# Loading merged into the first attention, weights in pieces of 512 KB, and LoRA folded into its weight

**Profiler page.** One profiled execution on the slowest core, in us unless ns is written; L12 is line 12 of the kernel. 1 busy time (PEld: TensorE's weight loads), 2 busy tenths in 40 slices (PEclk: granted clock), 3 DMA queues, 4 the chain that ended last, 5 costly groups with the idle time before them and its releaser, 6 DMA issues. The chain is left out here.

```text
span 2637.3 us, 35116 instructions
## 1 busy us (share of the span) xinstructions
PE 2438.0 (92%) x11832; PEld 1972.2 (75%) x11832; DVE 1180.5 (45%) x2001; ACT 927.6 (35%) x2403; POOL 903.9 (34%) x687
## 2 busy tenths in 40 slices
PE   2999999999999989998999998768999999998999
PEld 1888888888888868886777776657777777776787
DVE  5223222222222344434443445667666676666422
ACT  3344444443443321114353343343333443334000
POOL 4132221322213167743232223015434444433442
PEclk9999999999999989998999999779999999999999
DMA  3021110211102033201000001011111110110111
GB/s 127 20 60 28 48 52 16 60 31 45 52 16 60 0 117 98 94 25 39 24 18 18 21 0 36 29 35 51 32 32 39 36 32 24 32 28 17 52 47 44
DMA packets 55355, 107.89 MB, mean 41 GB/s; under 512 B 7569, under 2 KB 12177, under 8 KB 55185
## 3 DMA queue, kind: packets, MB, share of 16 engines
q1 hardware_dynamic: 52288, 96.38, 12.4%
q0 software_dynamic: 3024, 11.01, 1.2%
HBM read 105.27 MB, written 2.10 MB: 41 GB/s over the span
## 5 line engine op out<-in xcount | busy, mean ns | idle before, releaser
L497 POOL TENSOR_TENSOR l_probs<-l_probs,l_recip 128x512 f32<-128x512 f32 (+1 forms) x160 | 194.0, 1213 | 764.1 <-DVE l_recip L817 450.7
L64 PE MATMUL ps<-l_wo_hi,l_heads_hi 128*128 128x512 f32 (+1 forms) x640 | 262.3, 410 | 29.5 <-DVE all_x L835 23.7
L64 PE MATMUL ps<-all_xn_hi,l_wq_hi 128*128 128x512 f32 (+1 forms) x640 | 260.9, 408 | 3.1 <-ACT l_q L658 3.1
L67 PE MATMUL ps<-all_xn_hi,l_wq_lo 128*128 128x512 f32 (+1 forms) x640 | 253.7, 396 | 0.0
L68 PE MATMUL ps<-all_xn_lo,l_wq_hi 128*128 128x512 f32 (+1 forms) x640 | 253.6, 396 | 0.0
L68 PE MATMUL ps<-l_wo_lo,l_heads_hi 128*128 128x512 f32 (+1 forms) x640 | 251.2, 393 | 0.0
L67 PE MATMUL ps<-l_wo_hi,l_heads_lo 128*128 128x512 f32 (+1 forms) x640 | 249.5, 390 | 0.0
L680 ACT ACTIVATE l_probs<-l_probs,l_neg_max 128x128 f32<-128x128 f32 x512 | 200.1, 394 | 119.9 <-DVE l_neg_max L805 65.4
L828 DVE TENSOR_TENSOR l_heads_lo<-ps,l_heads_hi 128x512 fp32r<-128x512 f32 (+1 forms) x160 | 110.0, 688 | 280.6 <-ACT l_heads_hi L694 279.2
L835 DVE TENSOR_TENSOR all_x<-all_x,ps 128x512 f32<-128x512 f32 x160 | 109.8, 686 | 268.7 <-PE ps L68 268.6
L694 ACT CAST l_heads_hi<-ps 128x512 fp32r<-128x512 f32 (+1 forms) x160 | 93.8, 586 | 299.8 <-PE ps L68 250.0
(11 more groups left out here) (307 smaller groups left out, 5676.8 us busy)
## 6 DMA issues: line engine op xcount, KB each, us to landing
l_stage<-in_l_wq SPq DMA_DIRECT2D x64, 256.0 KB, 2.6
l_stage<-in_l_wo SPq DMA_DIRECT2D x64, 256.0 KB, 2.6
glu_scales<-in_glu_scale SPq DMA_DIRECT2D x21, 512.0 KB, 4.2
glu_stage<-in_glu_w POOLq DMA_DIRECT2D x21, 512.0 KB, 5.0
l_stage<-in_l_wk SPq DMA_DIRECT2D x40, 256.0 KB, 2.6
l_stage<-in_l_wv SPq DMA_DIRECT2D x40, 256.0 KB, 2.6
moe_stage<-in_experts SPq DMA_DIRECT2D x32, 256.0 KB, 2.6
l_stage<-in_l_wq SPq DMA_DIRECT2D x16, 192.0 KB, 2.4
```

The source lines that it names most:

```text
L64: ins = nc.tensor.matmul(out, wh, xh, start=first, stop=False)
L67: nc.tensor.matmul(out, wl, xh, start=False, stop=False)
L497: nc.gpsimd.tensor_tensor(pj, pj, recip[:, n, :].unsqueeze(2).to_broadcast([P, HB, NK]), ALU.mult).then_inc(probs_ready, 1)
```

**Old kernel.**

| | before |
|---|---|
| median of 3 runs | 2639.66 us (2634.49 to 2646.94) |
| profiled execution: its own time / span | 2638.95 us / 2637.3 us |
| PE (TensorE matmul) busy | 2438.0 us (92%), 11,832 instructions |
| DVE / ACT / POOL busy | 1180.5 / 927.6 / 903.9 us |
| mean granted TensorE clock | 0.977 |
| loads of the attentions, 256 KB | `l_stage<-in_l_wk` and the like, 2.6 us to landing |

**Reference program.**

```python
x = x + _L0_xattn_ref(_layernorm(x), ctx_4096, mask, position_bias, ln_weight, w_q, w_k, w_v, w_out)
...
x = x + _L1_ffn_ref(_layernorm(x), W, bias, A, Bf, coeffs, scales)
...
def _L0_xattn_ref(hidden_states, key_value_states, attention_mask, position_bias, ln_weight, w_q, w_k, w_v, w_out):
    x = _rmsnorm(hidden_states, ln_weight)      # 32 heads of 128
    h_q, h_k, h_v = x @ w_q.T, key_value_states @ w_k.T, key_value_states @ w_v.T
    score = jnp.einsum('bqhd,bkhd->bhqk', h_q, h_k) + position_bias[None]
    score = softmax(where(m, score, -inf))      # rows without any key become 0
    attn = jnp.einsum('bhqk,bkhd->bqhd', score, h_v)
    return hidden_states + attn @ w_out.T

def _L1_ffn_ref(x, W, bias, A, Bf, coeffs, scales):
    out = jnp.einsum('bsd,od->bso', x, W) + bias
    xa = jnp.einsum('bsd,erd->ebsr', x, A)      # 16 adapters of rank 16
    upd = jnp.einsum('ebsr,eor,e->bso', xa, Bf, coeffs * scales)
    return out + upd
```

**Change tried.** The load phase is gone. The first attention gets a function of its own: it loads context and x in halves, its first group begins with new steps (C splits a quarter of the context of one half, Y a first weight piece, M makes the moments of a half, X norms, transposes and splits one token tile), and the weights come in two pieces of 512 KB per matrix (8 pieces in a group). All four K of a half are kept, the output has two banks, the head one. The LoRA stage gets a function of its own, too: it folds B A, scaled, into the dense weight and then runs the dense product alone. The other low-rank stage keeps its steps.

```diff
-def load_phase(nc, G, d):
...
+def lora_phase(nc, G, d):
+
+    RT, OUTS = 2, 4
+    with ExitStack() as ctx:
+        t = Tiles(nc, ctx, "lora")
...
+        @block.gpsimd
+        def _(pool):
+            pool.wait_ge(a_in, 16)
+            for r in range(RT):
+                rounded(nc, G, a[0][:, r, :], a_raw[:, r, :]).then_inc(a_hi, 1)
+                pool.wait_ge(a_hi, r + 1)
+                nc.gpsimd.tensor_tensor(a[1][:, r, :], a_raw[:, r, :], a[0][:, r, :].bitcast(F32), ALU.subtract
+                                        ).then_inc(a_ready, 1)
+                pool.wait_ge(b_hi, r + 1)
+                nc.gpsimd.tensor_tensor(b[1][:, r, :], b_f[:, r, :], b[0][:, r, :].bitcast(F32), ALU.subtract
+                                        ).then_inc(b_ready, 1)
+            for c in range(C):
+                pool.wait_ge(w_hi, c + 1)
+                nc.gpsimd.tensor_tensor(w[1][:, c, :], w_f[:, c, :], w[0][:, c, :].bitcast(F32), ALU.subtract
+                                        ).then_inc(w_ready, 1)
+
+        @block.tensor
+        def _(pe):
+            norm.tensor(pe)
+            pe.wait_ge(norm.lo_done, C)
+            for r in range(RT):
+                pe.wait_ge(a_ready, r + 1)
+                pe.wait_ge(b_ready, r + 1)
+                for c in range(C):
+                    last = product(nc, G.ps[:, c, :], at(a, ALL, r, slice(c * P, (c + 1) * P)), at(b, ALL, r),
+                                   r == 0, r == RT - 1)
+                    if r == RT - 1:
+                        last.then_inc(folded, 1)
+            pe.wait_ge(norm.lo_done, B)
+            for tile in range(B):
+                toks = slice(tile * P, (tile + 1) * P)
+                if tile >= OUTS:
+                    pe.wait_ge(added, tile - OUTS + 1)
+                for c in range(C):
+                    if tile == 0:
+                        pe.wait_ge(w_ready, c + 1)
+                    last = product(nc, G.ps[:, OUTS + tile % OUTS, :], at(G.xn, ALL, c, toks), at(w, ALL, c),
+                                   c == 0, c == C - 1)
+                last.then_inc(projected, 1)
+
+        @block.scalar
+        def _(act):
+            def leading_b():
+                for r in range(RT):
+                    act.wait_ge(b_scaled, r + 1)
+                    nc.scalar.copy(b[0][:, r, :], b_f[:, r, :]).then_inc(b_hi, 1)
+
+            norm.scalar(act, leading_b)
+            for c in range(C):
+                act.wait_ge(w_summed, c + 1)
+                nc.scalar.copy(w[0][:, c, :], w_f[:, c, :]).then_inc(w_hi, 1)
+
+        @block.vector
+        def _(v):
+            def scaled_b():
+                v.wait_ge(small_in, 32)
+                nc.vector.tensor_tensor(weight[:], factors[:, 0, :], factors[:, 1, :], ALU.mult).then_inc(weighed, 1)
+                v.wait_ge(weighed, 1)
+                v.wait_ge(b_in, 16)
+                for r in range(RT):
+                    nc.vector.tensor_scalar(b_f[:, r, :], b_raw[:, r, :], weight[:, r:r + 1], None, ALU.mult
+                                            ).then_inc(b_scaled, 1)
+
+            norm.vector(v, scaled_b)
+            v.wait_ge(w_in, 16)
+            for c in range(C):
+                v.wait_ge(folded, c + 1)
+                nc.vector.tensor_tensor(w_f[:, c, :], w_raw[:, c, :], G.ps[:, c, :], ALU.add).then_inc(w_summed, 1)
+            v.wait_ge(bias_in, 16)
+            for tile in range(B):
+                x = G.x[:, tile, :]
+                v.wait_ge(projected, tile + 1)
+                nc.vector.tensor_tensor(x, x, G.ps[:, OUTS + tile % OUTS, :], ALU.add).then_inc(added, 1)
+                v.wait_ge(added, tile + 1)
+                nc.vector.tensor_tensor(x, x, bias[:], ALU.add).then_inc(biased, 1)
+                v.wait_ge(biased, tile + 1)
+                tile_stats(nc, G, tile)
+
+
...
-L0 = Attention(
-    "l0", groups=8, dh=128, shared_kv=False, on_latents=False, scale=1.0, bias=True, mask="bool", rope=False,
-    order="aQ0 aK0 W0 aQ1 aK1 aS0 aQ2 aS1 aE0 aN0 aK2 aE1 W1 aQ3 aK3 aS2 aN1 aT0 aE2 aN2 W2 bQ0 bK0 aS3 aT1 "
-          "aE3 bQ1 bS0 aT2 aN3 aV0 W3 bK1 aT3 aV1 aA0 aV2 aA1 aV3 aO0 bQ2 aA2 bE0 bS1 bE1 bN0 aA3 bQ3 bT0 aO1 "
-          "bN1 bK2 W4 bK3 bT1 W5 bS2 bS3 bE2 bE3 bN2 bN3 aO2 W6 bV0 bT2 W7 bV1 bT3 W8 aO3 bA0 W9 bV2 bA1 W10 "
-          "W11 bO0 bV3 bA2 bO1 bA3 W12 W13 W14 bO2 bO3 W15")
...
+FIRST_GROUP = (
+    "aC0 aC1 Y0 aC2 aC3 Y1 aK0 aM0 aK1 Y2 aX0 aK2 aX1 aK3 Y3 aX2 aV0 aX3 bC0 aV1 bC1 bM0 aV2 bC2 Y4 "
+    "aV3 bC3 Y5 bX0 aQ0 bX1 aQ1 aS0 bX2 aQ2 aS1 aE0 bX3 aQ3 aN0 W0 aS2 aE1 bK0 aN1 aS3 aE2 bK1 aT0 "
+    "aN2 aE3 bK2 W1 aT1 aN3 bK3 aT2 ")
+EVERY_GROUP = (
+    "aK0 W0 aK1 aK2 W1 aK3 aV0 aV1 aV2 aV3 aQ0 aQ1 aS0 aQ2 aS1 aE0 aQ3 aN0 aS2 aE1 bK0 aN1 aS3 aE2 bK1 aT0 "
+    "aN2 aE3 bK2 aT1 aN3 bK3 aT2 ")
+REST_OF_GROUP = (
+    "bV0 aT3 W2 bV1 aA0 bQ0 aA1 W3 aO0 bQ1 aA2 bS0 aO1 bQ2 bE0 aA3 bS1 bN0 bQ3 bE1 bS2 bN1 bE2 bS3 bN2 W4 aO2 "
+    "bT0 bE3 bT1 bN3 aO3 W5 bT2 bV2 bT3 bA0 bV3 bA1 W6 bO0 bA2 bO1 bA3 W7 bO2 bO3")
+
+
...
+    KINDS = ("K", "V", "Q")
+    HEADS = 2 * NJ
+    JOBS = sum(s[1] in KINDS for s in REST)
+    WIDE, STAGES, NW = 2, 2, 8
+    NY = 6
+    NO = NW // 4
+    PROJ, SCORE, TURN, HEAD, OUT = 0, 2, 4, 5, 6
+    P_RING = H_RING = 2
...
+        wq, wk, wv = t.pair("wq", [P, C, D]), t.pair("wk", [P, C, D]), t.pair("wv", [P, C, D])
+        wo = t.pair("wo", [dh, NJ, D])
+        stage = t.sb("stage", [P, STAGES, WIDE, D])
+        q, k = t.sb("q", [dh, 2, HALF]), t.sb("k", [dh, NJ, HALF])
+        v = t.sb("v", [P, 2 * HB, NJ * dh])
+        probs = t.sb("probs", [P, P_RING, HB * P])
+        probsT = t.sb("probsT", [P, NJ, HB * P])
+        heads = t.pair("heads", [dh, H_RING, NJ * P])
...
+        def first_piece(n):
+            return (("wk", wk), ("wv", wv), ("wq", wq))[n // NO], slice(n % NO * WIDE, (n % NO + 1) * WIDE)
+
+        def piece(n):
+            return (("wo", wo), ("wk", wk), ("wq", wq), ("wv", wv))[n // NO], slice(n % NO * WIDE, (n % NO + 1) * WIDE)
+
+        def place_of(g, n):
+            return g * NW + NY + n
+
+        def each_group(eng, group):
+            group(0, FIRST, True)
+            with eng.Fori(1, NG - 1) as g:
+                group(g, REST, True)
+            group(NG - 1, REST, False)
+
+        @block.sync
+        def _(sp):
+            def load(name, g, c, place, slot):
+                sp.wait_ge(stage_free, place + 1)
+                sp.dma_start(stage[:, slot], d["l0_" + name][g, c].rearrange("c p d -> p c d")).then_inc(staged[slot], 16)
+
+            def group(g, more):
+                for n in range(NW if more else NO):
+                    (name, _), c = piece(n)
+                    load(name, g if n < NO else g + 1, c, place_of(g, n), n % STAGES)
+                    if n == NO - 1:
+                        sp.wait_ge(bias_free, g + 1)
+                        sp.dma_start(bias[:], d["bias"][g]).then_inc(bias_in, 16)
+
+            for n in range(NY):
+                (name, _), c = first_piece(n)
+                load(name, 0, c, n, n % STAGES)
+            with sp.Fori(0, NG - 1) as g:
+                group(g, True)
+            group(NG - 1, False)
+
...
+            def low_half(w, c, slot, place):
+                pool.wait_ge(w_hi, place + 1)
+                nc.gpsimd.tensor_tensor(w[1][:, c, :], stage[:, slot], w[0][:, c, :].bitcast(F32), ALU.subtract
+                                        ).then_inc(w_ready, 1)
+                pool.wait_ge(w_ready, place + 1)
+                pool.sem_inc(stage_free, 1)
+
+            def group(g, steps, more):
+                for half, kind, n in steps:
+                    if kind == "Y":
+                        (_, w), c = first_piece(n)
+                        low_half(w, c, n % STAGES, n)
+                    elif kind == "W" and (more or n < NO):
+                        (_, w), c = piece(n)
+                        low_half(w, c, n % STAGES, place_of(g, n))
...
+                        if half == 0 and n == 0:
+                            w_pieces = {"K": NO, "V": 2 * NO, "Q": 3 * NO} if at_start else {"K": -2 * NO, "Q": -NO, "V": 0}
+                            pe.wait_ge(w_ready, w_pieces[kind] if at_start else g * NW + NY + w_pieces[kind])
+                        if at_start and n == 0 and kind == "K":
+                            pe.wait_ge(ctx_out, C * (half + 1))
+                        if at_start and n == 0 and kind == "Q":
+                            pe.wait_ge(xn_out, HB * (half + 1))
+                        job(g, half, kind, n)
...
+                    elif kind == "X":
+                        tile = batch_no(half, n)
+                        bank = NORM_BANK + tile % HB
+                        if tile == 0:
+                            pe.wait_ge(ident_in, 16)
+                        pe.wait_ge(h_ready, tile + 1)
+                        if tile >= HB:
+                            pe.wait_ge(xn_out, tile - HB + 1)
+                        for c in range(C):
```

(159 more changed lines are left out.)

220 lines of the change are left out of this document (added).

**After the run.** New time over old: 1.0271, so slower.

The changed kernel takes 2714.49 us (median of 4 runs, 2713.41 to 2715.02), the kernel before beside it 2639.26 us: the ratio is 1.0271, with a 95% interval of 1.0253 to 1.0288. It is 75 us slower, outside the predicted range and on the other side of the forecast.

The account below looks back on a forecast made before the run. The prediction took TensorE to bound the kernel except at two starts. Savings of 28 (start), 14.6 (LoRA stage) and 3 us (loop) sum to 45.6, giving 2594 us, range 2579 to 2612.

Parts of the forecast that it names:

- the new order in the group loop: First attention, 80 to 840 us: new orders, second output bank and half as many loads return only 3 us.
- The start: First 80 us: keys and values no longer wait for the whole norm; idle 49.6 to some 22 us, 28 saved.
- the LoRA stage: LoRA stage: folding into the weight drops 72 products, 16.6 us, less about 2 us more idle; 14.6 net.
- The rival: Steady loop: 1,024-element splits on GpSimd and single head bank lose 7 us per group, about 2650 us; slower 0.02.
- the first product: At the start: first key or value product, needing half the context and two weight pieces, estimated at 13 us.
- waits behind it: At the start: VectorE's norm, low halves of the context and mask hold TensorE back another 8 to 9 us.

**Why the prediction was wrong.**

It said 2594 us, faster, and gave a slower kernel a chance of 0.02; the kernel takes 2714.49 us, 75 us more than the kernel before (2639.26).

**The main cause of the loss.** In the first attention the probabilities of the heads (four in each half of the batches) have two slots. VectorE can therefore take the scores of head i only when the transpose of head i-2 has freed a slot. The new order puts ScalarE's exponentials of head 2 ahead of its copy of the bank into which the probabilities of head 0 were transposed, and the transpose of head 1 waits for that copy. Transpose of head 0, scores, maximum and exponentials of head 2, copy, transpose of head 1 became one serial chain of 5.7 to 6.1 us. TensorE had one product of 2.8 us to fill it, and between the first two transposes of the second half of the batches none. It waited for such copies 32 times, 86.6 us in all, up to 5.5 us at a time.

With the exponentials moved behind the copies in ScalarE's order alone, everything on TensorE untouched, the kernel took 2670.59 us; with the reciprocals and scalings moved ahead of the score steps as well, 2640.40; with four slots instead of two and the changed order kept (and pieces of 256 KB), 2626.33, the waits down to 18.9 us. Two independent repairs, one of the order and one of the slots, each take back over 70 us. That shows the cause of the loss.

The Trainium skill ("PSUM — Partial Sum Buffer", section "Engine vs sequencer instructions") says that the queues of ScalarE, VectorE and GpSimd are strictly first in, first out. The trace agrees: on ScalarE the copy of a K product that was done at 454.60 us started only at 458.99, behind the exponentials that stood ahead of it.

**The clock added to it.** The first attention from 80 us to its end, in the kernel before and then in the changed kernel; columns are length, busy (count) for PE, PEld, DVE, ACT and POOL, clock, DMA share, GB/s:

```profile
80.00:942.80 862.80, 844.92 (x4268) 700.86 (x4266) 243.56 (x464) 351.27 (x944) 216.27 (x182) 1.00 0.13 37
```

```profile
80.00:1031.00 951.00, 853.23 (x4188) 704.40 (x4186) 250.43 (x463) 330.02 (x874) 206.30 (x125) 0.96 0.10 33
```

A TensorE instruction took 203.7 ns of busy time (853.23 us over 4188) where it took 198.0 (844.92 over 4268). Over 4188 instructions that is 24 us. In both repairs without long waits the clock of this stretch was 1.00. With the order repaired an instruction took 198.7 ns, so by this estimate some 21 of the 24 us go with the clock. The granted clock around the waits of one group of the changed kernel, columns as above:

```profile
460.10:463.00 2.90, 2.90 (x15) 2.45 (x16) 1.95 (x3) 0.00 (x0) 0.00 (x0) 1.00 0.00 0
465.80:467.00 1.20, 1.20 (x5) 1.20 (x6) 0.00 (x0) 0.48 (x2) 0.53 (x1) 0.50 0.00 0
470.00:474.00 4.00, 4.00 (x22) 3.28 (x21) 0.00 (x0) 2.02 (x3) 1.08 (x1) 1.00 0.00 0
501.20:506.70 5.50, 0.02 (x1) 0.02 (x1) 2.32 (x5) 3.06 (x10) 1.04 (x1) 0.69 0.00 0
506.70:508.00 1.30, 1.30 (x5) 1.23 (x6) 0.09 (x1) 0.00 (x0) 0.00 (x0) 0.50 0.00 0
```

After the first wait of 2.28 us the clock still read 1.00; after the second, at 465.80, it read 0.50, the lower of its two levels, and by 470 us it was back. It fell again during the wait of 5.5 us.

The time by which the first attention grew splits up as follows: 79.9 us more idle time after 80 us (97.8 against 17.9) and 24 us more for the same instructions, less about 16 us for the 80 or so instructions that the new start had already done, make 88 us.

**The step that failed: that the new order in the group loop could return only a few microseconds, counted as a gain of 3.** That term was a loss of 104 us, 80 of idle time and 24 of slower instructions. The forecast took the small idle time of the old loop, 11.3 us in 760, as a bound on what the order can do, which bounds only the gain. It didn't walk the new order engine by engine. The old string has aT0 (transpose of head 0, half a) before aE2 (exponentials of head 2) and several steps between aT0 and aT1 (the products bQ0 and bK0 and the scores aS3); the new one has aE2 before aT0 and one product, bK2, between aT0 and aT1. Both strings and the two slots were in the diff. The old kernel had two slots as well; its transposes waited 5.6 us in all.

**The sum as measured.** The start gave about 16 us instead of 28 and the LoRA stage 16.6 instead of 14.6; the loop took 104, and the other stages 3. That is the 74.5 us by which the span grew.

**The rival had the right side, too small a size and the wrong mechanism.** It feared 7 us per group, 2650 us in all, from 1,024-element splits on GpSimd that delay the scaling of the probabilities, and from the single head bank. The loss was 13 us per group, 10.8 of them waits for ScalarE's copies. With pieces of 256 KB in the same new order the kernel still took 2712.46 us, so the wide splits are innocent but for 2 us; no wait of the head products for their bank shows among TensorE's waits of this stretch.

**The start: right in direction, too large.** It was to save 28 us, with the first product at about 13 us and 22 us idle by 80 us. TensorE was ahead by some 80 instructions at 80 us, 16 us at 198 ns each, with 33.5 us idle and a clock of 0.86 to 1.00. The first product began at 19.3 us, 6 later than forecast. Of the 14.1 us of waits behind it, forecast as 8 to 9 us for VectorE, 5.4 were for VectorE's norm and 8.7 for GpSimd's splits of the first V and Q pieces. ScalarE issued the loads itself and came to its first work only at 10.07 us. ScalarE's timeline at the start of the changed kernel, columns are start, duration, engine and operation, idle time before; then VectorE's and GpSimd's:

```profile
5.84 4.21 ACTq L1785 DMA_DIRECT2D l_probsT<-in_l_mask  x1
10.07 1.28 ACT L1805 ACT_TABLE_LOAD   x1 [10.07 <-issue]
11.37 1.14 ACT L1805 CAST all_ctx_hi<-l_v 128x512 fp32r<-128x512 f32 x2
```

```profile
12.02 1.29 DVE L1921 TENSOR_TENSOR all_ctx_lo<-l_v,all_ctx_hi 128x512 fp32r<-128x512 f32 x2 [12.02 <-ACT all_ctx_hi L1805]
14.00 5.18 DVE L1921 TENSOR_TENSOR all_ctx_lo<-l_v,all_ctx_hi 128x512 fp32r<-128x512 f32 x2 [0.69 <-ACT all_ctx_hi L1805]
```

```profile
13.53 2.36 POOL L1667 TENSOR_TENSOR l_wk_lo<-l_stage,l_wk_hi 128x1024 fp32r<-128x1024 f32 x1 [12.56 <-ACT l_wk_hi L1790]
16.07 2.57 POOL L1667 TENSOR_TENSOR l_wk_lo<-l_stage,l_wk_hi 128x1024 fp32r<-128x1024 f32 x1 [0.18 <-POOL l_wk_lo L1667]
```

Issuing the mask's load alone took 4.21 us. Then two low halves of the context took 5.18 us on VectorE while GpSimd split weights, where two had just taken 1.29 us. The Trainium skill ("SBUF — State Buffer", section "SBUF: two separate sides") says that a VectorE instruction with two SBUF inputs and a GpSimd instruction that reads SBUF lock a shared port pair, that the one that starts first has it for its whole instruction, and that the other blocks. The rows agree with it: GpSimd's two splits cover 13.53 to 18.64 us, and VectorE's two low halves last from 14.00 to 19.18. No run here took the two apart. The forecast had priced the splits and the transfers, not the issue time nor this collision.

**LoRA: right.** Forecast was a saving of 14.6 us by 72 fewer products; the starts of the stages show 16.6, and with the new LoRA stage alone the kernel took 2631.35 us against 2644.26, 12.9 us less. The idle time of the stage grew by 1.3 us (8.5 against 7.2), where 2 were forecast.

**What stays open.** With exponentials, reciprocals and scalings moved, the kernel ended only 4 us under the kernel before, though the LoRA stage alone gives 13. Its first attention still ended 17.1 us later than before and waited 34.6 us at the transposes. With four slots the first attention ended 1.7 us earlier than before, with 18.9 us of these waits left. So neither repair turned the new loop into a gain. Whether an order with more TensorE work between the transposes keeps the start's gain was not tried.

**What to carry to other kernels.**

When steps are reordered across in-order engines, follow one slot around its circle: who frees it, which engine fills it next, and what stands in that engine's queue ahead of the step that the freer waits for; then compare the circle's time with the work that the bounding engine has between its two ends. A low idle time before bounds what a new order can gain and says nothing about what it can lose. A step that empties a bank belongs ahead of a step that waits for a result of other engines, when the bounding engine needs that bank.

**What the runs showed of the hardware that was not expected.**

- Waits of up to 5.5 us, 32 of them in 950 us, went with a mean clock of 0.96 instead of 1.00 and with some 24 us more busy time besides their own 86.6. After two waits of 2.28 us, and in a single wait of 5.5 us, the granted clock fell to 0.50.
- Ten loads issued from ScalarE's queue kept it from its own work until 10.07 us; the one with 128 KB for the mask took 4.21 us to issue.
- At the start the products came every 0.43 us (19.85 us, then 20.27 and 20.70 for the second to the fourth) and lasted 0.63 us each, where later ones come every 0.23 us and last 0.39. The window from 19 to 25 us reads a clock of 1.00. But a product of the same size after the wait of 2.28 us, at 468.00 us, where the clock reads 0.50, also lasts 0.63 us. So the first products look like work at the lower level, whatever the window reads; from 25.65 us they last 0.39.
- Pieces of 512 KB landed in 3.4 to 3.5 us and pieces of 256 KB in 2.6 to 2.7, and in the same order of steps the kernel took 2714.49 us with the one and 2712.46 with the other.
